# One Softplus for the step sizes, three buffers of h, sums six places later, no loop

### What does this kernel compute?

```python
x = x + 0.5 * ffn(layernorm(x), W_r, W_k, W_v, mu_r, mu_k)
x = x + ssm(layernorm(x), x_proj_w, x_proj_b, dt_proj_w, dt_proj_b, A_log)
x = x + 0.5 * ffn(layernorm(x), W_r, W_k, W_v, mu_r, mu_k)

def ffn(x, ...):                      # x_prev: x one token earlier
    xr = mu_r * x + (1 - mu_r) * x_prev
    xk = mu_k * x + (1 - mu_k) * x_prev
    return sigmoid(xr @ W_r.T) * (square(relu(xk @ W_k.T)) @ W_v.T)

def ssm(x, ...):
    dt_r, B, C = split(x @ x_proj_w.T + x_proj_b, [64, 80])
    dt = softplus(dt_r @ dt_proj_w.T + dt_proj_b)
    # h[t] = exp(dt[t] * A) * h[t-1] + dt[t] * x[t] * B[t], for each channel and each of 16 states
    return einsum('bldn,bln->bld', h, C)
```

### What does the change do?

The step sizes were made of Abs, Relu, Exp and Ln on ScalarE and an addition on GpSimd; now they are one Softplus on ScalarE for each of the four groups, read one phase after its bank is filled. The buffer relu is gone: the key's values lie in the gate's buffer, with waits that keep the two uses apart. h has three buffers, the sums come six phases behind the scans, all of K1 stands in the chunk's own step, the statistics of the first norm are four phases later, and every engine's program is written out without the loop.

```diff
+H_DEEP = 3
-SUM_LATER = 4
+SUM_LATER = 6
...
-ORDER = (some("K1", 0, 3) + some("R1", 0, 0, 1, 2, 3)
+ORDER = (some("K1", 0, 0, 1, 2, 3) + some("R1", 0, 0, 1, 2, 3)
...
-         + some("T1", -1, 2) + some("V2", 2, 2) + some("T1", -1, 3) + some("V2", 2, 3)
-         + some("K1", -1, 0, 1, 2))
+         + some("T1", -1, 2) + some("V2", 2, 2) + some("T1", -1, 3) + some("V2", 2, 3))
...
-ACT_STEPS = {"T": 2, "Z": 1, "K": 3, "R": 1, "V": 0, "P": 2, "C": 1, "D": 2}
-LATER = dict(T=0, Z=1, K=1, R=1, V=0, P=1, C=0, D=0, mix=1)
-LOGARITHMS = 4
-STATS_SLOT = 9
+ACT_STEPS = {"T": 2, "Z": 1, "K": 3, "R": 1, "V": 0, "P": 2, "C": 1, "D": 1}
+LATER = dict(T=0, Z=1, K=1, R=1, V=0, P=1, C=0, D=1, mix=1)
+STATS_SLOT = 10
...
-        relu = sb("relu", [P, DG, T])
         gate = sb("gate", [P, TT, D])
+        key = gate
-        h = sb("h", [P, 2, DG, T])
+        h = sb("h", [P, H_DEEP, DG, T])
...
-            for i in range(-1, 3):
-                body(Step(i, None, chunks))
-            with eng.Fori(0, (chunks - PER_BATCH) // PER_BATCH) as turn:
-                for i in range(3, 3 + PER_BATCH):
-                    body(Step(i, turn, chunks))
-            for i in range(chunks - 1, chunks + 3):
-                body(Step(i, None, chunks))
+            for i in range(-1, chunks + 3):
+                body(Step(i, chunks))
...
-            def step_sizes(it, j):
-                for g in range(DG):
-                    pool.wait_ge(log_done, count(it, log_done, DG * j + g + 1))
-                    pool.tensor_tensor(dt[:, j % 2, g], dt[:, j % 2, g], relu[:, g], ALU.add).then_inc(
-                        dt_ready, 1)
...
                 elif what == "K" and step == 0:
-                    act.activation(relu[:, k], src, ACT.Relu).then_inc(free, 1)
+                    if (which := ffns.index((KIND[piece[1]], j))) > 0:
+                        kind, before = ffns[which - 1]
+                        act.wait_ge(*read_through(it, before, f"V{kind + 1}", k))
+                    act.activation(key[:, k], src, ACT.Relu).then_inc(free, 1)
...
                 elif what == "R":
-
+                    act.wait_ge(key_split, after(DG * ffn_number(KIND[piece[1]], j) + k + 1))
                     act.activation(gate[:, k], src, ACT.Tanh, scale=0.5).then_inc(free, 1)
...
-                elif what == "D" and step == 0:
-                    act.activation(dt[:, j % 2, k], src, ACT.Abs)
                 elif what == "D":
-                    act.activation(relu[:, k], src, ACT.Relu).then_inc(free, 1)
+                    act.activation(dt[:, j % 2, k], src, ACT.Softplus).then_inc(free, 1)
...
-            def exponential(it, j, g):
-                act.wait_ge(*read_through(it, j, "D", g))
-                act.activation(dt[:, j % 2, g], dt[:, j % 2, g], ACT.Exp, scale=-1.0).then_inc(exp_done, 1)
-            def logarithms(it, j):
-                for g in range(DG):
-                    act.wait_ge(exp_done, count(it, exp_done, DG * j + g + 1))
-                    act.activation(dt[:, j % 2, g], dt[:, j % 2, g], ACT.Ln, bias=1.0).then_inc(log_done, 1)
...
-                    if (at := count(it, h_turned, TT * (N * j + n - 1))) is not None:
+                    if (at := after(TT * (N * j + n - H_DEEP + 1))) is not None:
                         dve.wait_ge(h_turned, at)
...
-                dve.tensor_tensor_scan(h[:, n % 2, g], dec[:, unit % 2], dbx[:, n % 2, g],
+                dve.tensor_tensor_scan(h[:, (N * j + n) % H_DEEP, g], dec[:, unit % 2], dbx[:, n % 2, g],
...
-                if (at := count(it, summed, N * TT * j + unit - 1)) is not None:
+                if (at := after(N * TT * j + unit - 1)) is not None:
                     pe.wait_ge(summed, at)
```

More of the change, by code:

```diff
@@ L110, in timetable @@
         read_at[p, k] = at
[L111 to L116, removed]
         if p[0] == "K":
@@ L160, with __init__ @@
 class Step:
-    def __init__(self, i, turn, chunks):
-        self.i, self.turn, self.chunks = i, turn, chunks
+    def __init__(self, i, chunks):
+        self.i, self.chunks = i, chunks
     def has(self, lag):
@@ L187, in macaron_kernel @@
     pe_share, act_share, dve_share, pool_share = timetable()
-    fills_per_chunk = len(ORDER)
-    assert chunks % PER_BATCH == 0 and chunks >= 8 and (PER_BATCH * fills_per_chunk) % RING == 0
+    assert chunks % PER_BATCH == 0 and chunks >= 8
     with ExitStack() as ctx:
@@ L196, in ps, with sem @@
             return ctx.enter_context(nc.psum_tensor(name, shape, F32))
[L198 to L203, removed]
+        def sem(name):
+            return ctx.enter_context(nc.semaphore(name))
         eye = sb("eye", [P, P])
@@ L259, in macaron_kernel @@
         a_exp = sem("a_exp")
[L260 to L295, removed]
+        x_in = [sem(f"x_in{b}") for b in range(RING)]
@@ new lines, in macaron_kernel @@
+        stored = sem("stored")
+        scratch_in = sem("scratch_in")
+        b_in = [sem(f"b_in{b}") for b in range(2)]
+        filled = sem("filled")
+        done = [sem(f"done{b}") for b in range(RING)]
+        bn_done = [sem(f"bn_done{k}") for k in range(3)]
+        stats_ready = [sem(f"stats_ready{k}") for k in range(3)]
+        small = [sem(f"small{k}") for k in range(3)]
+        normed = [sem(f"normed{k}") for k in range(3)]
+        turned = sem("turned")
+        carried = sem("carried")
@@ L297, in ffn_number, with after @@
+        squared = sem("squared")
+        rounded = sem("rounded")
+        key_split = sem("key_split")
+        x_added = sem("x_added")
+        u_ready = sem("u_ready")
+        dbx_ready = sem("dbx_ready")
+        saved = sem("saved")
+        dec_ready = sem("dec_ready")
+        scanned = sem("scanned")
+        h_turned = sem("h_turned")
+        summed = sem("summed")
+        def after(value):
+            return value if value > 0 else None
         def ffn_number(kind, j):
@@ L301, in ffn_number @@
             return min(2 * j + 3, chunks + j)
+        ffns = sorted(((kind, j) for kind in range(2) for j in range(chunks)), key=lambda of: ffn_number(*of))
         def bank(j, piece, k):
@@ L306, in bank_filled @@
         def bank_filled(it, j, piece, k):
-            return filled, count(it, filled, fills[j, piece, k] + 1)
+            return filled, after(fills[j, piece, k] + 1)
         def read_through(it, j, piece, k):
             b = bank(j, piece, k)
-            return done[b], count(it, done[b], fills[j, piece, k] // RING + 1)
+            return done[b], after(fills[j, piece, k] // RING + 1)
         def transposed_before(it, phase):
@@ L349, in load_b, with dram_chunk @@
                 sp.dma_start(b_all[:, half], rows).then_inc(b_in[half], 16)
-            def dram_chunk(tensor, it, j):
-                chunk = tensor[j] if it.turn is None else tensor[it.turn * PER_BATCH + j]
-                return chunk.rearrange("(t p) d -> p t d", p=P)
+            def dram_chunk(tensor, j):
+                return tensor[j].rearrange("(t p) d -> p t d", p=P)
             def body(it):
@@ L357, in body @@
                     j = it.i - 3
-                    sp.wait_ge(x_added, count(it, x_added, TT * (ffn_number(1, j) + 1)))
-                    sp.dma_start(dram_chunk(out, it, j), xs[:, j % RING]).then_inc(stored, 16)
-                    sp.wait_ge(stored, count(it, stored, 16 * (j + 1)))
+                    sp.wait_ge(x_added, after(TT * (ffn_number(1, j) + 1)))
+                    sp.dma_start(dram_chunk(out, j), xs[:, j % RING]).then_inc(stored, 16)
+                    sp.wait_ge(stored, after(16 * (j + 1)))
                 if it.has(-1):
                     j = it.i + 1
-                    sp.dma_start(xs[:, j % RING], dram_chunk(x, it, j)).then_inc(x_in[j % RING], 16)
+                    sp.dma_start(xs[:, j % RING], dram_chunk(x, j)).then_inc(x_in[j % RING], 16)
                 if it.has(1):
                     for group in range(2, N // BG):
-                        sp.wait_ge(dbx_ready, count(it, dbx_ready, N * (it.i - 1) + BG * (group - 1)))
+                        sp.wait_ge(dbx_ready, after(N * (it.i - 1) + BG * (group - 1)))
                         load_b(it.i - 1, group)
@@ L374, in body @@
                     sp.dma_start(scratch[j % 2, 0:N // 2], bc_t[0:N // 2, :]).then_inc(scratch_in, 16)
-                    if (at := count(it, dbx_ready, N * j - BG)) is not None:
+                    if (at := after(N * j - BG)) is not None:
                         sp.wait_ge(dbx_ready, at)
                     sp.dma_start(scratch[j % 2, N // 2:N], bc_t[N // 2:N, :]).then_inc(scratch_in, 16)
-                    sp.wait_ge(scratch_in, count(it, scratch_in, 32 * (j + 1)))
+                    sp.wait_ge(scratch_in, after(32 * (j + 1)))
                     load_b(j, 0)
-                    if (at := count(it, dbx_ready, N * j)) is not None:
+                    if (at := after(N * j)) is not None:
                         sp.wait_ge(dbx_ready, at)
@@ L406, in scale_and_shift @@
             def scale_and_shift(it, j, kind):
```

(119 more changed lines are left out.)

### What does the profiler show before the change?

One profiled execution on the slowest core, in us unless ns is written; L12 is line 12 of the kernel. 1 busy time (PEld: TensorE's weight loads), 2 busy tenths in 40 slices (PEclk: granted clock), 3 DMA queues, 4 the chain that ended last, 5 costly groups with the idle time before them and its releaser, 6 DMA issues. The chain is left out here.

```text
span 4708.3 us, 62495 instructions
## 1 busy us (share of the span) xinstructions
PE 4042.5 (86%) x17664; PEld 2490.8 (53%) x17664; DVE 4483.4 (95%) x5729; ACT 2977.6 (63%) x4899; POOL 3513.1 (75%) x2188
## 2 busy tenths in 40 slices
PE   5788988988988888988888888988988888988966
PEld 3455555555555555555555555555555555555544
DVE  1899999999999999999999999999999999999995
ACT  3566766656766666766666666666766666766653
POOL 2777787777887787777777777777877777877773
PEclk8799999999999999999999999999999999999978
DMA  1011111111110111110111110111110111110110
GB/s 67 27 41 46 50 50 37 41 50 46 50 50 28 51 50 46 50 51 28 50 46 49 51 46 32 50 46 51 50 46 32 50 46 50 50 46 32 41 41 23
DMA packets 73416, 210.50 MB, mean 45 GB/s; under 512 B 6273, under 2 KB 6529, under 8 KB 72642
## 3 DMA queue, kind: packets, MB, share of 16 engines
q1 hardware_dynamic: 73026, 205.98, 12.5%
HBM read 171.35 MB, written 34.60 MB: 44 GB/s over the span
## 5 line engine op out<-in xcount | busy, mean ns | idle before, releaser
L468 POOL TENSOR_TENSOR dbx<-u,b_all 128x2048 f32<-128x2048 f32 x512 | 2333.4, 4557 | 1.4 <-issue 1.2
L505 ACT ACTIVATE dec<-dt,neg_a 128x512 f32<-128x512 f32 x2048 | 1417.0, 692 | 1407.8 <-DVE h L636 1362.7
L636 DVE TENSOR_TENSOR_SCAN h<-dec,state,dbx 128x512 f32<-128x512 f32 x1536 | 1951.2, 1270 | 25.3 <-POOL state L452 11.1
L737 PEld LDWEIGHTS h_tok<-eye,h 128*128 128x128 f32 x8192 | 1011.6, 144 | 1452.5 <-issue 1147.4
L737 PE MATMUL h_tok<-eye,h 128*128 128x128 f32 x8192 | 1292.9, 282 | 504.3 <-DVE h L636 416.2
L652 DVE SCALAR_TENSOR_TENSOR xs<-h_tok,bc_tok,xs 128x512 f32<-128x512 f32 x2048 | 1484.1, 725 | 27.1 <-PE h_tok L737 24.1
L787 PE MATMUL ring<-mixed,w_k 128*128 128x512 f32 x2048 | 1016.2, 611 | 41.3 <-DVE mixed L686 41.3
L787 PE MATMUL ring<-w_r,mixed 128*128 128x512 f32 x2048 | 996.3, 595 | 0.0
L636 DVE TENSOR_TENSOR_SCAN h<-dec,dbx 128x512 f32<-128x512 f32 x512 | 618.4, 1208 | 14.4 <-ACT dec L505 12.7
L426 POOL TENSOR_TENSOR xs<-xs,gated 128x512 f32<-128x512 f32 x256 | 327.3, 1284 | 331.6 <-DVE gated L700 328.4
L787 PEld LDWEIGHTS ring<-mixed,w_k 128*128 128x128 f32 x2048 | 354.0, 197 | 268.3 <-issue 251.5
(11 more groups left out here) (54 smaller groups left out, 3010.8 us busy)
## 6 DMA issues: line engine op xcount, KB each, us to landing
b_all<-scratch_b SPq DMA_DIRECT2D x256, 512.0 KB, 3.6
xs<-in_x SPq DMA_DIRECT2D x32, 1024.0 KB, 5.5
out_y<-xs SPq DMA_DIRECT2D x32, 1024.0 KB, 5.2
w_k<-in_wk_t SPq DMA_DIRECT2D x1, 1024.0 KB
w_r<-in_wr_t SPq DMA_DIRECT2D x1, 1024.0 KB
h<-in_wv_t SPq DMA_DIRECT2D x1, 1024.0 KB
scratch_b<-bc_t SPq DMA_DIRECT2D x64, 16.0 KB
w_x<-in_xp_t SPq DMA_DIRECT2D x1, 192.0 KB
```

What stands on the lines that cost most here:

```text
L468: pool.tensor_tensor(dbx[:, n % 2], u[:], b_n, ALU.mult).then_inc(dbx_ready, 1)
L505: act.activation(dec[:, unit % 2], dt[:, j % 2, g], ACT.Exp, scale=neg_a[:, g, n:n + 1]).then_inc(dec_ready, 1)
L636: dve.tensor_tensor_scan(h[:, n % 2, g], dec[:, unit % 2], dbx[:, n % 2, g], 0.0 if j % PER_BATCH == 0 else state[:, n, g:g + 1], ALU.mult ...
L737: ins = pe.transpose(h_tok[:, unit % 2, g * P:(g + 1) * P], h[:, m % 2, g, t * P:(t + 1) * P], eye[:])
```

### How long did it take before?

| | before |
|---|---|
| time, median of three runs | 4710.54 us |
| profiled execution's own span | 4708.3 us |
| VectorE (DVE) busy | 4483.4 us, 95% |
| TensorE (PE) busy | 4042.5 us, 86% |
| GpSimd (POOL) busy | 3513.1 us, 75% |
| ScalarE (ACT) busy | 2977.6 us, 63% |
| DVE idle ahead of the sums, most of it for PE's h_tok | 27.1 us |
| ACT table loads from 1000 to 4000 us | 42 of 1283 ns |

### Faster or slower?

Slower: a run takes 21.3% more time than it did.

The changed kernel takes 5718.19 us (median of four runs, 5707.62 to 5724.2) beside 4710.8 us of the kernel before. The ratio is 1.2128, with a 95% interval of 1.2095 to 1.2161: slower by 1007 us.

What follows compares the result with a forecast made beforehand. The prediction took VectorE to bound the steady stage. Its terms, 4710 - 45 + 384 + 96 + 96, gave about 5240 us, lowered to 5180 because stalls partly cover each other; range 4730 to 5400 us.

Steps and rivals of the forecast that it cites:

- VectorE's reads of the V banks: VectorE reads each V bank right behind the sum, so waits for TensorE: 1.5 us on average, 384 us in all.
- ScalarE's reads: First T of each feed-forward block, read in its own phase, holds up ScalarE's decays: 96 us.
- Softplus: Step sizes on ScalarE: six table loads instead of two, 5.1 us more, perhaps 3 reaching the scans: 96 us.
- The loop: Loop boundaries on VectorE: about 6 us each, writing the program out removes some seven, at most 45 us gained.
- The cover: Stalls ahead of VectorE partly cover each other, so the sum of about 5240 was lowered to 5180 us.

### Why the direction was right and the size too small

The main cause of the 1007 us is the later sums. With only the sums put back to four phases behind the scans, the changed kernel takes 4875.12 us instead of 5718.19, so this number alone costs 843 us (807 us where both kernels have Relu in place of Softplus). The wait is in plain sight in the profile: h_tok has two buffers, so TensorE's transposes of one unit wait for VectorE's sum of the unit two before. With six phases, that sum is made in the same phase as the transposes, and TensorE's idle time for sums ahead of the transposes rises from 66 to 1265 us. Everything that TensorE does behind them in its program order comes later, while the timetable of the readers stayed where it was. With five phases the kernel takes 4894.57 us, almost the time of four: what counts is whether the last phase of slack is left.

The prediction said slower, with 5180 us and a range of 4730 to 5400 us, and named this mechanism. The time lies above the range. Point by point:

- VectorE's reads of the V banks (the last product of the feed-forward block). It said that each read, due right behind the sum in the phase of the bank's filling, would wait 1.5 us on average, 384 us in all. In the trace the waits are 490 us, of which 78 us, at the start and the end, were there before. With these reads set two phases later the time falls by 383 us. The cause was right. That the total fits so well is partly luck: 225 of the 256 reads waited, not all, and the waits were longer, the added 412 us being about 1.9 us for each.
- ScalarE's reads. This is the step that failed most. The prediction took only the first T of each feed-forward block (T are the normed tokens that TensorE turns for it) and gave it 96 us. Of the 843 us of the later sums, V takes 383, so some 460 us are left for what hangs on ScalarE. That is a difference, and no run moved these reads alone, but the traces bear it out: with the V reads set later, VectorE waits 225 us more for decays and 221 us more for T than with the sums four behind, 446 of the 460 us. ScalarE runs in program order too, and in the changed kernel it waits for TensorE at nearly every kind of bank:

```profile
ACT mixed L492 <- PE ring L705: 850.8, 183, 8.3
ACT gate L500 <- PE ring L714: 479.3, 226, 7.6
ACT gate L510 <- PE ring L714: 300.4, 167, 3.0
ACT bc_tok L518 <- PE ring L708: 124.6, 32, 4.0
```

  These are the reads of T (before 141 us), of the feed-forward block's products K (59) and R (27), and of C (1), the turned B and C of the state-space block. With the sums put back to four they are 150, 58, 32 and 18 us. Behind each of these in ScalarE's stream is a decay that a scan needs. So even with Relu in place of Softplus, and no table load after the start, VectorE waits 242 us for decays at six phases (3.3 us at four), and 145 us for the mixing of T; and with V set later the waits at T only grow, to 259 us.
- Softplus. The prediction expected six table loads a chunk instead of two, in three groups, which the trace shows. It let 3 us a chunk reach the scans, 96 us. With Relu in its place the kernel gains 229 us at six phases and 193 us at four, which is 7.2 and 6.0 us a chunk of the 7.7 us that six loads of 1.28 us take. So most of it gets through: the three groups let the scans wait for 2.60, 1.89 and 2.48 us in one chunk. The mis-sized step is the cover of the two buffers (dec) into which ScalarE makes decays ahead of the scans. Before, the loads around Ln fell where VectorE had mixing and gate products to do, and it waited for no decay there; the three Softplus groups fall where it has only scans and sums, 1.84 us a phase, and ScalarE needs about 4 us from one decay to the next. The Trainium skill (ScalarE: Activation LUTs, "Table sets: the hidden batching unit") says to batch calls by table set rather than by function; the trace agrees, as the four Ln in one group cost two loads and the four Softplus in three groups six.
- The loop. The prediction took at most 45 us for writing the program out. Alone in the kernel before it brings 29 us, so each of the seven boundaries cost about 4 us and not the 6 that one stretch of the trace had suggested. The other parts (a shared gate buffer, a third h buffer, the moved K1) show no cost: with the sums at four and Relu the kernel takes 4682.18 us, and the kernel before without its loop 4676.2 us.
- The cover. The prediction took 60 us off its sum, as the stalls would partly cover each other. They do a little: V set later took 413 us off the waits for V but only 383 us off the time, as the waits for T grew by 95 us. But terms that are too small by about 360 us (ScalarE) and 100 to 130 us (Softplus) outweigh that.

The steps from one kernel to the next, as measured, lead from the one time to the other: 4705.66 - 23 (loop and the rest) + 193 (Softplus at four phases) + 843 (six phases instead of four) = 5718 us.

### What carries over to other kernels?

Where a reader frees a buffer late, the producer that refills the buffer comes late too, and with it all that stands behind it in its program order: before you move one reader, list every other reader of that producer and count how many phases each has to spare. The cost has an edge: between sums five and six phases behind lay 824 us, between four and five 19, so try the step between. A new activation function is to be priced by its table loads, and by how much work its consumer has at that place, not by the instructions that it replaces.

### What did the runs show of the hardware?

In some stretches behind its waits TensorE runs at a lower clock, in others not. In the V stage of the changed kernel the granted clock changes within a few microseconds. The windows show it; the columns are the length, the busy time (instructions) of PE, PEld, DVE, ACT and POOL, the granted clock as a share of full speed, and the DMA's share and GB/s:

```profile
2500.00:2505.00 5.00, 2.11 (x11) 1.15 (x10) 2.80 (x3) 2.74 (x4) 0.00 (x0) 1.00 0.00 0
2505.00:2510.00 5.00, 4.62 (x16) 3.11 (x14) 2.00 (x4) 2.76 (x7) 4.61 (x2) 0.66 0.00 0
...
2513.00:2516.00 3.00, 2.69 (x9) 1.88 (x7) 0.27 (x1) 0.00 (x0) 0.00 (x0) 0.63 0.01 4
...
2519.00:2522.00 3.00, 3.00 (x12) 2.51 (x11) 1.71 (x3) 1.92 (x4) 0.00 (x0) 0.50 0.02 5
2522.00:2526.00 4.00, 3.12 (x20) 2.36 (x18) 2.79 (x5) 0.54 (x1) 0.00 (x0) 1.00 0.00 0
```

0.50 is the lower of its two levels, 1.2 GHz; shortly before, the transposes had stood for 2.72 us (at 2512.34) and 2.62 us (at 2518.31), each waiting for a sum. But the transposes at 2504.18 had stood for 2.89 us and ran at the full clock, in 0.66 us; the clock fell behind them. At the lower clock four transposes take 1.06 to 1.09 us instead of 0.60 to 0.66 (at 2506.93 and 2512.34), also where VectorE waits for the V bank. Of the 490 us of these waits, 94 us pass while the trace has the clock at the lower level, so the clock should have a part in them; what they would be at the full clock was not measured. The clock alone doesn't explain the times: over 1000 to 4000 us its mean is 0.98 before and 0.94 after, but 0.96 both with the sums four behind and with the V reads set later, which takes 460 us more, and 0.99 with the sums five behind, which is no faster than four.

A switch of tables cost no more than its load here: a load starts at 2664.17 us, takes 1.28 us, and the Softplus starts at 2665.46.
